# Cross attention: the last 26 keys of two query tiles and two heads, packed by GpSimd and turned in one transposition

## The diff under test

GpSimd copies the last 26 keys' probabilities of two tiles of two heads into a buffer `xpad` with 32 columns each (the six beyond stay zero from one early fill), before the pieces of the step in which those probabilities are made. TensorE turns this 128 x 128 buffer once, in place of four 128 x 26 tiles; the rows of the result are tile, head, key. ScalarE copies it out in two parts of 64 partitions by 128. The weighing of these keys then takes each head's 32 rows at a partition offset of 32 per head, so the values of the last keys are computed twice, once for each of the two offsets. `xpad` existed for the last attention of the kernel; its filling with zeros moves to the start.

```diff
@@ -381,6 +381,7 @@
             v_ready = sem("v_ready")
             max_done = sem("max_done")
             turned_full = sem("turned_full")
+            tails_ready = sem("tails_ready")
             turned_act = sem("turned_act")
             turned_dve = sem("turned_dve")
             spread_full = sem("spread_full")
@@ -570,6 +571,7 @@
             g.memset(triu[:, :], 1.0)
             g.memset(ones64[:, :], 1.0)
             g.memset(neghalf[:, :], -0.5)
+            g.memset(xpad[:, :, :, :], 0.0).then_inc(q.xpad_zero, 1)
             g.memset(ones[:, :], 1.0).then_inc(q.pool_step, 1)
             pool.wait_ge(q.pool_step, see.next(q.pool_step))
             g.affine_select(out=ident[:, :], in_=ident[:, :], compare_op=ALU.not_equal, fill=1.0, base=0,
@@ -632,8 +634,23 @@
                 elif p.what == "ck":
                     rope_sum(KTc[:, p.j, :])
 
+            def pack_tails(step):
+
+                g_, r = step.g, 2 * (step.g % 4)
+                pool.wait_ge(q.probs_ready, 2 * g_ + 2)
+                if see.n.get("tails_ready", 0) == 0:
+                    pool.wait_ge(q.xpad_zero, 1)
+                else:
+                    pool.wait_ge(q.turned_full, 2 * g_ - 2)
+                see.expect(q.tails_ready)
+                for t in range(2):
+                    ins = g.tensor_copy(xpad[:, g_ % 2, 2 * t:2 * t + 2, 0:C2], ring[:, r:r + 2, t * C + P:t * C + C])
+                ins.then_inc(q.tails_ready, 1)
+
             def layers():
                 for step in ORDER.steps:
+                    if step.after and step.after.unit.cross:
+                        pack_tails(step.after)
                     for p in step.pieces:
                         piece(p)
 
@@ -675,7 +692,6 @@
                 low_weights(wl[e % 2], ew1[e % 2][:, :], wh[e % 2])
             norm_powers()
             g.memset(Vx[:, :, :, DK:32], 0.0).then_inc(q.xpad_zero, 1)
-            g.memset(xpad[:, :, :, :], 0.0).then_inc(q.xpad_zero, 1)
             pool.wait_ge(q.xpad_zero, 2)
             g.memset(Vx[:, :, :, DK:DK + 1], 1.0).then_inc(q.xpad_zero, 1)
             norm_powers()
@@ -1182,10 +1198,14 @@
             def turned_out(step, half):
                 u, k, g = step.unit, step.k, step.g
                 act.wait_ge(q.turned_full, 2 * g + half + 1)
-                if u.cross:
-                    n = C2 if half else P
+                if u.cross and half:
+                    for t in range(2):
+                        ins = c.activation(turned_cross(u)[0:2 * 32, 1, 0, (2 * k + t) * P:(2 * k + t + 1) * P],
+                                           bank[5][2 * 32 * t:2 * 32 * t + 2 * 32, 0:P], ACT.Copy)
+                    ins.then_inc(q.turned_act, 1)
+                elif u.cross:
                     w = slice(k * 2 * P, (k + 1) * 2 * P)
-                    c.activation(turned_cross(u)[0:n, half, :, w], bank[4 + half][0:n, :].rearrange("p (e t) -> p e t", e=2),
+                    c.activation(turned_cross(u)[:, 0, :, w], bank[4][:, :].rearrange("p (e t) -> p e t", e=2),
                                  ACT.Copy).then_inc(q.turned_act, 1)
                 else:
                     c.activation(turned_self(u)[:, half, :, k * P:(k + 1) * P],
@@ -1202,7 +1222,7 @@
                 elif p.what == "v":
                     values(Vs[:, p.b * TB + p.j, :], bank[p.bank][:, :])
                 elif p.what == "cv":
-                    n = C2 if p.j % 2 else P
+                    n = 2 * 32 if p.j % 2 else P
                     values(Vc[0:n, p.j, :], bank[p.bank][0:n, :])
                 elif p.what == "first":
                     for e in range(2):
@@ -1422,12 +1442,14 @@
                 r = 2 * (g % 4)
                 pe.wait_ge(q.probs_ready, 2 * g + (2 if u.cross else half + 1))
                 free(4 + half)
-                if u.cross:
-                    n, c0 = (C2, P) if half else (P, 0)
+                if u.cross and half:
+                    pe.wait_ge(q.tails_ready, see.next(q.tails_ready))
+                    ins = turn(bank[5][:, 0:P], xpad[:, g % 2, :, :].rearrange("p j c -> p (j c)"), ident[:, :])
+                elif u.cross:
                     for e in range(2):
                         for t in range(2):
-                            o = bank[4 + half][0:n, (2 * e + t) * P:(2 * e + t + 1) * P]
-                            ins = turn(o, ring[:, r + e, t * C + c0:t * C + c0 + n], ident[:, :])
+                            o = bank[4][:, (2 * e + t) * P:(2 * e + t + 1) * P]
+                            ins = turn(o, ring[:, r + e, t * C:t * C + P], ident[:, :])
                 else:
                     for t in range(TB):
                         ins = turn(bank[4 + half][:, t * P:(t + 1) * P], ring[:, r + half, t * P:(t + 1) * P], ident[:, :])
@@ -1447,9 +1469,10 @@
                         pe.wait_ge(q.turned_dve, ORDER.turned[u.end][1])
                 for e in range(2):
                     w = slice((2 * u.j + e) * DH, (2 * u.j + e + 1) * DH)
-                    if u.cross:
-                        n = C2 if k else P
-                        vals, src = Vc[0:n, 2 * u.b + k, w], turned_cross(u)[0:n, k, e, :]
+                    if u.cross and k:
+                        vals, src = Vc[32 * e:32 * e + 32, 2 * u.b + 1, w], turned_cross(u)[32 * e:32 * e + 32, 1, 0, :]
+                    elif u.cross:
+                        vals, src = Vc[:, 2 * u.b, w], turned_cross(u)[:, 0, e, :]
                     else:
                         vals, src = Vs[:, u.b * TB + k, w], turned_self(u)[:, e, k, :]
                     ins = mm(bank[6][rows_of(e), :], vals, src, start=(k == 0), stop=(k == u.tiles - 1))
@@ -1477,6 +1500,14 @@
             def value_tile(i, src, w):
                 free(i)
                 mm(bank[i][0:src.shape[-1], :], src, w[:, :], start=True, stop=True).then_inc(q.v_full, 1)
+                lend([i], q.v_ready)
+
+            def last_values(i, src, w):
+
+                free(i)
+                for e in range(2):
+                    ins = mm(bank[i][32 * e:32 * e + 32, :], src, w[:, :], start=True, stop=True)
+                ins.then_inc(q.v_full, 1)
                 lend([i], q.v_ready)
 
             def contract(i, lhs, w, chunks):
@@ -1518,7 +1549,10 @@
                 elif p.what == "cv":
                     c0 = j // 2 * C + j % 2 * P
                     pe.wait_ge(q.w_cross, 48 * (p.l + 1))
-                    value_tile(i, ctxT[:, c0:c0 + (C2 if j % 2 else P)], cv)
+                    if j % 2:
+                        last_values(i, ctxT[:, c0:c0 + 32], cv)
+                    else:
+                        value_tile(i, ctxT[:, c0:c0 + P], cv)
                 elif p.what == "first":
                     scores(p.step)
                 elif p.what == "pv":
```

## The computation

```python
def attn_block(xq, ctx, Wq, Wk, Wv, Wo, bo, pe_q, pe_k, mask):
    q = (xq @ Wq).reshape(b, n, HEADS, DH).transpose(0, 2, 1, 3)   # HEADS = 8, DH = 64, n = 512
    k = (ctx @ Wk).reshape(b, j, HEADS, DH).transpose(0, 2, 1, 3)  # cross: j = 154
    v = (ctx @ Wv).reshape(b, j, HEADS, DH).transpose(0, 2, 1, 3)
    q, k = apply_rope(q * DH ** (-0.5), pe_q), apply_rope(k, pe_k)
    sim = jnp.einsum('bhid,bhjd->bhij', q, k)
    a = jax.nn.softmax(sim, axis=-1)
    out = jnp.einsum('bhij,bhjd->bhid', a, v)
    return out.transpose(0, 2, 1, 3).reshape(b, n, INNER) @ Wo + bo

for l in range(4):
    h = rmsnorm(x, sg[l]); x = attn_block(h, h, sWq[l], sWk[l], sWv[l], sWo[l], sbo[l], pe_q, pe_q, mask) + x
    h = rmsnorm(x, cg[l]); x = attn_block(h, chunked_seq, cWq[l], cWk[l], cWv[l], cWo[l], cbo[l], pe_q, pe_k, None) + x
    h = rmsnorm(x, fg[l]); x = gelu(h @ fW1[l] + fb1[l]) @ fW2[l] + fb2[l] + x
```

## Baseline

| | before |
|---|---|
| device time, median of 3 runs | 1397.63 us (1396.97 to 1398.51) |
| the profiled execution: its own time, its span | 1397.06 us, 1395.0 us |
| TensorE busy (matmuls) | 1255.1 us, 90% of the span |
| VectorE, ScalarE, GpSimd busy | 710.3, 742.3, 399.2 us |
| share of the chain that ended last | PE 83%, DVE 9%, POOL 3%, ACT 2% |
| cross stage of layer 0, 201 to 245 us: busy PE, ACT, DVE, POOL | 39.62, 27.32, 19.00, 9.99 of 44 us |

### One profiled run, no edit

How to read it: one execution, slowest core, us unless ns; L and a number is a source line. 1 busy time by engine, 2 the same in 40 slices (tenths; PEclk the granted TensorE clock), 3 DMA queues, 4 the chain that set the end, 5 groups by cost and what they waited for, 6 DMA issues and landing times.

```text
span 1395.0 us, 21171 instructions
## 1 busy us (share of the span) xinstructions
PE 1255.1 (90%) x7630; PEld 754.9 (54%) x7630; DVE 710.3 (51%) x2061; ACT 742.3 (53%) x1897; POOL 399.2 (29%) x379
## 2 busy tenths in 40 slices
PE   4499998989999898999989899998759995898898
PEld 2244555554455464445556445465449993454687
DVE  6665554356555435555543555644334115675454
ACT  1176666637666654765664576665323444364332
POOL 1343332254332316324321633422220101110100
PEclk8599999999999999999999999999969998899799
DMA  4000000010000001000000000000011100000010
GB/s 142 0 1 0 24 1 9 23 29 2 0 24 8 2 24 29 1 1 23 9 24 8 16 1 1 16 2 1 1 56 31 38 25 0 1 1 1 9 35 24
DMA packets 27096, 22.49 MB, mean 16 GB/s; under 512 B 4342, under 2 KB 22131, under 8 KB 26995
## 3 DMA queue, kind: packets, MB, share of 16 engines
q1 hardware_dynamic: 26995, 21.14, 5.2%
HBM read 20.60 MB, written 0.52 MB: 15 GB/s over the span
## 4 chain that ended last, share of the span: by engine, by line
PE 83%; DVE 9%; POOL 3%; ACT 2%; issue 1%; DMA 0%; SPq 0%; DVEq 0%; POOLq 0%
PE bank L1455 13%; PE bank L1414 10%; PE bank L1433 8%; PE bank L1474 7%; PE bank L1486 6%; PE bank L1466 4%; PE bank L1631 4%; PE bank L1430 4%; PE bank L1407 3%; PE bank L1479 3%; PE bank L1569 2%; PE bank L1571 2%; PE bank L1570 2%; PE bank L1847 2%; PE bank L1538 1%; PE bank L1735 1%
## 5 line engine op out<-in xcount | busy, mean ns | idle before, releaser
L798 DVE CUSTOM_DVE_ANT_0 bank<-bank,maskrow 128x512 f32<-128x512 f32 x256 | 172.3, 715 | 151.5 <-PE bank L1414 151.3
L1179 ACT ACTIVATE probs<-bank,tops 128x512 f32<-128x512 f32 x256 | 174.3, 685 | 128.0 <-DVE tops L798 127.9
L612 POOL TENSOR_TENSOR rot<-rot,sin 128x512 f32<-128x512 f32 (+1 forms) x112 | 134.3, 1199 | 376.2 <-DVE rot L787 376.2
L1191 ACT ACTIVATE KA<-bank 128x512 f32<-128x512 f32 x256 | 139.1, 600 | 31.8 <-PE bank L1433 31.8
L1414 PE MATMUL bank<-QA 64*128 64x512 f32 x512 | 146.6, 653 | 7.7 <-DVE rot L787 7.0
L1433 PEld LDWEIGHTS bank<-ident,probs 128*128 128x128 f32 x1024 | 116.8, 141 | 54.4 <-issue 45.5
L1433 PE MATMUL bank<-ident,probs 128*128 128x128 f32 x1024 | 134.7, 274 | 2.3 <-ACT Vs L1156 2.3
L1455 PE MATMUL bank<-KA,Vs 128*64 128x512 f32 x512 | 135.4, 615 | 0.0
L1175 ACT ACTIVATE probs<-bank,tops 128x154 f32<-128x154 f32 x256 | 95.5, 383 | 57.1 <-DVE tops L795 56.6
L614 POOL TENSOR_TENSOR QA<-rot 128x512 f32<-128x512 f32 x96 | 121.8, 1269 | 7.5
L786 DVE TENSOR_TENSOR rot<-bank,cos 128x512 f32<-128x512 f32 (+1 forms) x112 | 73.8, 659 | 74.3 <-PE bank L1474 55.6
(11 more groups left out here) (250 smaller groups left out, 2191.5 us busy)
## 6 DMA issues: line engine op xcount, KB each, us to landing
f<-in_fW SPq DMA_DIRECT2D x8, 256.0 KB, 3.1
Vc<-in_wup SPq DMA_DIRECT2D x8, 192.0 KB, 2.5
wk<-in_sWk SPq DMA_DIRECT2D x4, 256.0 KB, 2.8
wq<-in_sWq SPq DMA_DIRECT2D x4, 256.0 KB, 3.2
wv<-in_sWv SPq DMA_DIRECT2D x4, 256.0 KB, 4.1
wo<-in_sWo SPq DMA_DIRECT2D x4, 256.0 KB, 3.7
ck<-in_cWk SPq DMA_DIRECT2D x4, 256.0 KB, 2.7
cv<-in_cWv SPq DMA_DIRECT2D x4, 256.0 KB, 3.1
```

Of the source, the lines that this page charges most:

```text
L612: g.tensor_tensor(turned, turned, tab, ALU.mult).then_inc(q.pool_step, 1)
L798: v.tensor_tensor_reduce(bank[i][:, :], bank[i][:, :], maskrow[:, u.b * S:(u.b + 1) * S], -SCALE, 3.0e38, ALU.add, ALU.min, tops[:, g % 4, ...
L1179: c.activation(to, bank[i][:, :], ACT.Exp, bias=tops[:, g % 4, e, 0:1], scale=-1.0, accum_out=sums[:, n, k, e:e + 1]).then_inc(q.probs_rea ...
L1191: c.activation(turned_self(u)[:, half, :, k * P:(k + 1) * P], bank[4 + half][:, :].rearrange("p (c t) -> p c t", t=P), ACT.Copy).then_inc( ...
```

## A guess before measuring

TensorE was taken to set the pace in the cross units, holding 83% of the span in the chain of waits. 28.8 us saved less 12.8 us of waits left 16 us: 1381.6 us, range 1373 to 1391.

## On the chip

The kernel now needs 1.0% less time.

| | before | after |
|---|---|---|
| device time, median | 1397.45 us (1396.97 to 1398.51, 4 runs) | 1383.53 us (1381.62 to 1384.21, 4 runs) |
| ratio, 95% interval | | 0.9896 (0.9885 to 0.9908) |
| profiled execution: its time, its span | 1397.06, 1395.0 us | 1384.20, 1382.5 us |
| TensorE busy, matmuls issued | 1255.1 us, 7630 | 1234.2 us, 7454 |
| VectorE, ScalarE, GpSimd busy | 710.3, 742.3, 399.2 us | 710.0, 741.9, 423.2 us |

A forecast was written before the change was run, and what follows sets the result against it.

The forecast's parts named there:

- main claim: Cross units: TensorE sets the pace, and a tail transposition of 26 columns costs what a full one costs.
- The terms that the prediction priced at nothing: Cross steps: the tails' weighing streams as many columns as before, ScalarE's two copies replace one; both priced at nothing.
- The gain: Cross stages, TensorE: 192 fewer tail transpositions at 0.15 us of busy time each, worth 28.8 us.
- The waits: GpSimd's packing ahead of rope sums and behind norms, plus VectorE's residuals: 3.2 us per layer, 12.8 us in all.
- The late step: Each layer's late step: packing after the exponentials delays the next queries' rope sum and so the scores; 1.3 us per layer.
- The other waits: VectorE's residuals and the norms on GpSimd, twice a layer, charged with another 1.9 us per layer.

## Afterwards

### Why the prediction was right, with two terms mis-sized

**The cause.** The change makes the kernel 13.9 us faster (1397.45 to 1383.53 us) because TensorE does five transpositions per cross step where it did eight. With the packed transposition repeated four times and all else as changed, the kernel took 1397.71 us, the time of before, so the three transpositions are worth 14.2 us. The prediction's main claim, that TensorE sets the pace of the cross stage and that a 26-key transposition costs as much as a full one, was right. A step's eight took 1.03 us from their first start to the scores, and the four full ones take 0.50 in the changed kernel, which leaves 0.53 us for the four 26-key ones; the packed one, which has the full size, took 0.54 us when it was done four times. The terms that the prediction priced at nothing were right too: the weighing of the last keys took 613 ns a matmul before and after, and ScalarE's two copies 0.56 us where the one of before took 0.57.

**The gain was mis-sized.** The prediction priced a transposition at 0.15 us, the busy time of its group over its count, and 192 of them at 28.8 us. Start to start, a step of eight took 1.03 us and a step of five 0.70, so each was worth 0.11 us and all of them 21 us. Matmuls of 273 ns each overlap, and a group's busy time includes the overlap with the group beside it; the two groups of the eight transpositions added up to 6.6 + 6.0 = 12.6 us (200.9 to 250 us), where their 81 matmuls ran in about ten rounds of 1.0 us. The Trainium skill ("Trainium Kernel Development and Optimization", section Performance Expectations) says it of whole kernels: matmul busy time "is a bad metric for how close a kernel is to roofline, because matmuls are pipelined". The trace agrees for a single group: 0.15 us by busy time, 0.11 by starts.

**The waits were mis-sized the other way.** The prediction charged 12.8 us for them; 9 us went. The 16 steps of a layer's cross stage, taken from its last key projection to the feed-forward's second product, could have gained 16 x 0.33 = 5.3 us, and the stage went from 79.78 to 76.77 us, a gain of 3.01. The two errors, 7.8 us too much gain and 3.7 us too much loss, partly cancelled, and that is luck. So is part of how near the total came: the four stages gave 12.0 of the 16 us forecast, and 1.9 us more came from outside them, which the prediction had no term for and whose cause is open.

**The late step was right in mechanism.** The prediction held that in step 38 GpSimd's packing must wait for the exponentials of that step and pushes the rope sum behind it until the scores of step 40 wait. The chain of waits of the changed kernel shows exactly that, link by link (start us, us, what):

```profile
470.79 0.77 PE bank L1427 x8
471.56 0.47 DVE tops L811
...
472.06 1.60 ACT probs L1191 x8
...
473.71 0.39 POOL xpad L647 x2
474.10 1.24 POOL rot L614
...
475.41 1.27 POOL QA L616
476.68 0.14 issue
476.82 0.80 PE bank L1427 x8
```

From scores to scores this is 6.0 us, as predicted. It cost 0.86 us per layer where 1.3 was charged, since TensorE could not have been there as early as the prediction held: the two steps between saved 0.66 us, not 0.83, and it had already stood 0.34 us for ScalarE's copy of the spread reciprocals in step 39. With the packing left out the stage was 0.86 us shorter, with the packing moved behind the rope sum in this one step it was shorter by the same 0.86; moved behind every rope sum it gained nothing, because then step 43 waited 0.81 us for the packed buffer.

**The other waits: the residuals cost, the norms on GpSimd did not.** The prediction put 1.9 us per layer down to VectorE's residuals and to packing behind GpSimd's norms. In the changed kernel TensorE never waits for the packed buffer, so no packing came late behind a norm. (It was close: with the reciprocals taken a step earlier, TensorE did wait 0.29 us in step 46 for a packing that stands behind a norm.) What was lost, 1.4 us per layer, are steps whose end was not TensorE's to set. In steps 34 and 44 the reciprocals queue on VectorE behind a residual and the statistics of the norm that follow it, which begin when TensorE's output projection (L1517) ends:

```profile
449.60 0.69 DVE L848 TENSOR_TENSOR y<-bank,y 128x512 f32<-128x512 f32 x1 [3.00 <-PE bank L1517]
...
452.50 0.17 DVE L862 TENSOR_SCALAR var<-var 128x4 f32<-128x4 f32 x1
452.58 0.20 DVE L832 RECIPROCAL recs<-sums 128x8 f32<-128x8 f32 x1
```

From residual to reciprocals this is 2.98 us in both kernels, so TensorE, which is there sooner, waits longer: 0.66 us before, 0.99 after, 0.33 lost each time. The rest is step 39 with ScalarE's copy (0.34 us) and some 0.4 us, most of it in steps 33 and 46. Taking the reciprocals a step earlier, ahead of the residual, gave 4.2 us (1383.53 to 1379.38), which shows that this wait was real; that it gave no more than half of the eight waits of 0.98 us shows that others stand close behind.

### What to carry to other kernels

Price an instruction of a pipelined engine by starts, not by busy time over count. The trace of before held that price: 32 matmuls of the same shape in a row, the output projection, start at 446.45 us and what follows at 450.12, which is 0.115 us each, where busy time over count gave 0.15 and the change 0.11. Then subtract, step by step, every step in which the engine already waits for another: in such a step a faster engine only waits longer (0.66 us became 0.99). Work handed to an idle engine costs by its place in that engine's order: 0.39 us of copies, placed ahead of one rope sum per layer, cost 3.4 us in all by the stages, and the same copies placed behind every rope sum cost as much elsewhere.

### What the runs showed of the hardware

Four transpositions of 26 columns took as long as four of 128, 0.53 and 0.54 us, though before the change the weight loads of the wide and the narrow kind took 141 and 94 ns (200.9 to 250 us):

```profile
L1430 PEld LDWEIGHTS bank<-ident,probs 128*128 128x128 f32 x42 | 4.8, 141 | 3.5 <-issue 2.8 <-ACT probs L1175 0.5
...
L1430 PEld LDWEIGHTS bank<-ident,probs 128*26 128x26 f32 x40 | 3.8, 94 | 0.5
...
L1486 PEld LDWEIGHTS bank<-wo,AT 128*128 128x128 f32 x32 | 3.6, 192 | 0.2 <-issue 0.2
```

The shorter load bought nothing here. The Trainium skill ("TensorE: Matmul & The Clock Gate", section LDWEIGHTS (loading the stationary operand)) says that the load's time goes by the columns of the stationary operand and not by its rows, columns over 1.2 in ns. The trace agrees in direction only: by that rule 128 and 26 columns would take 107 and 22 ns, an estimate, where 141 and 94 were measured. And the third line, loads of another operand with 128 columns, took 192 ns, so in this trace the columns alone do not set the time.
